# Weight maxima over the partitions by TensorE in place of GpSimd, and a stacked remainder in the second MLP product

### What is the reference?

```python
x = x + layernorm(attn(layernorm(x)))       # scores = x x^T, softmax, context: the first phase
x = x + layernorm(ffn(layernorm(x)))        # the second phase

# ffn, for each of 2 layers, windows of 128 rows, 8 heads of 64
h = shift_token(x)
q, k, v = split(h @ wqkv)                   # l2norm, scales, rotary
x = x + local_attention(q, k, v) @ wo
h = (shift_token(x) - mu) / sqrt(var + 1e-05) * lg + lb
a, g = split(h @ w1 + b1)                   # HID = 682 columns each
x = x + (a * gelu(g)) @ w2 + b2             # w2: 682 x 256
```

### What does the change do?

The maxima over the partitions, and the sum of the squares, leave GpSimd. TensorE transposes the 128 x 6 maxima into bank 7, VectorE takes the maximum of each of the 6 rows and spreads them on a diagonal, and TensorE multiplies that diagonal by a matrix of ones, so that every partition holds all six. A product with ones also sums the squares. The scales come one window later (14 in place of 13).

In the second MLP product the chunk of 42 rows takes two products in place of three. The low half of its hidden rows is put on partitions 64 to 105 beside the high half on 0 to 41, and the rows of w2 are loaded a second time at partition 64, so that one product of 128 rows gives high by high and low by high. All loads of w2 and wo now raise one semaphore.

```diff
+REST_PARTS = ((0, 0), (0, 1))
-W2_MAXIMA_AT, W1_MAXIMA_AT, SHARE_AT, SCALES_AT = 4, 6, 10, 13
+W2_MAXIMA_AT, W1_MAXIMA_AT, TOPS_AT, TURN_AT, SCALES_AT = 4, 6, 10, 12, 14
...
-                sp.dma_start(early.w2_f[0:REST, :, FULL, :], ...).then_inc(early.loaded_w2, 16)
+                for first_row in (0, SECOND_REST):
+                    sp.dma_start(early.w2_f[first_row:first_row + REST, :, FULL, :], ...).then_inc(early.loaded_w2, 16)
...
-            def share_tops():
-                pool.wait_ge(early.top_ready, 3)
-                nc.gpsimd.partition_all_reduce(early.top_all[:]..., early.top[:]..., P, RED_MAX).then_inc(early.top_shared, 1)
-                nc.gpsimd.partition_all_reduce(early.sq_all[:], early.top_sq[:], P, RED_ADD).then_inc(early.top_shared, 1)
...
-                    dve.wait_ge(early.loaded_w2, 16 * 3)
+                    dve.wait_ge(early.loaded_w2, 16 * (4 + LAYERS))
...
+            def highest_tops():
+                dve.wait_ge(early.top_turned, 1)
+                nc.vector.tensor_reduce(highest[:], ps[0:by_weight, 7, 0:P], AX.X, ALU.max).then_inc(early.tops, 1)
+                dve.wait_ge(early.tops, 3)
+                nc.vector.tensor_scalar(spread[:], ident_f[0:by_weight, 0:by_weight], highest[:], None, ALU.mult).then_inc(early.top_ready, 1)
...
             def scales():
                 dve.wait_ge(early.top_shared, 2)
+                nc.vector.tensor_copy(top_all[:].rearrange("p n l -> p (n l)"), ps[:, 6, 0:by_weight]).then_inc(early.tops, 1)
+                nc.vector.tensor_copy(early.sq_all[:], ps[:, 6, by_weight:by_weight + LAYERS]).then_inc(early.tops, 1)
+                dve.wait_ge(early.tops, 5)
...
+                def turn_tops():
+                    pe.wait_ge(early.top_ready, 3)
+                    nc.tensor.transpose(ps[0:by_weight, 7, 0:P], early.top[:].rearrange("p n l -> p (n l)"), ident_f[:]).then_inc(early.top_turned, 1)
+
+                def share_tops():
+                    pe.wait_ge(pool_consts, 2)
+                    pe.wait_ge(early.top_ready, 4)
+                    nc.tensor.matmul(ps[:, 6, 0:by_weight], ones[0:by_weight, :], spread[:], start=True, stop=True).then_inc(early.top_shared, 1)
+                    nc.tensor.matmul(ps[:, 6, by_weight:by_weight + LAYERS], ones[:], early.top_sq[:], start=True, stop=True).then_inc(early.top_shared, 1)
...
+                    elif i == TURN_AT:
+                        turn_tops()
+                    elif i == SCALES_AT:
+                        share_tops()
...
-                                for a, (hp, wp) in enumerate(PARTS):
+                                for a, (hp, wp) in enumerate(PARTS if c < FULL else REST_PARTS):
-                                                            start=(c == 0 and a == 0), stop=(c == HC - 1 and a == 2))
+                                                            start=(c == 0 and a == 0), stop=(c == HC - 1 and a == 1))
...
-                            nc.gpsimd.tensor_tensor(hid_hl[rows, 1, c, :], hid[rows, c, :], hid_hl[rows, 0, c, :], ALU.subtract).then_inc(hid_lo, 1)
+                            low = hid_hl[rows, 1, c, :] if c < FULL else hid_hl[SECOND_REST:SECOND_REST + REST, 0, c, :]
+                            nc.gpsimd.tensor_tensor(low, hid[rows, c, :], hid_hl[rows, 0, c, :], ALU.subtract).then_inc(hid_lo, 1)
+                            if c == FULL:
+                                pool.wait_ge(hid_lo, HC * (j + 1))
...
-                nc.gpsimd.memset(hid_hl[:, :, FULL, :], 0.0).then_inc(vk_cleared, 1)
+                nc.gpsimd.memset(hid_hl[:, 0, FULL, :], 0.0).then_inc(vk_cleared, 1)
```

More of the change, by code:

```diff
@@ L126, in __init__ @@
         self.w1_unit, self.w2_unit = sb("w1_unit", [P, LAYERS]), sb("w2_unit", [P, LAYERS])
-        self.cleared, self.loaded_bias, self.loaded_w2, self.loaded_wo = (sem(n) for n in (
-            "cleared", "loaded_bias", "loaded_w2", "loaded_wo"))
+        self.cleared, self.loaded_bias, self.loaded_w2 = (sem(n) for n in (
+            "cleared", "loaded_bias", "loaded_w2"))
         self.loaded_w1 = [sem(f"loaded_w1_{l}") for l in range(LAYERS)]
-        self.bias_done, self.w1_gained, self.maxima, self.tops, self.top_ready, self.top_shared = (sem(n) for n in (
-            "bias_done", "w1_gained", "maxima", "tops", "top_ready", "top_shared"))
+        self.bias_done, self.w1_gained, self.maxima, self.tops, self.top_ready, self.top_shared, self.top_turned = (sem(n) for n in (
+            "bias_done", "w1_gained", "maxima", "tops", "top_ready", "top_shared", "top_turned"))
         self.step, self.scale_ready = sem("step"), sem("scale_ready")
@@ L179, in phase_a @@
         zeros = sb("zeros", [LAYERS * B, D])
+        ones = sb("ones", [P, P])
+        by_weight = 3 * LAYERS
+        highest, spread = sb("highest", [by_weight, 1]), sb("spread", [by_weight, by_weight])
         ps = ctx.enter_context(nc.psum_tensor("a_ps", [P, 8, 512], F32))
@@ L220, in _ @@
                 sp.dma_start(x_ring[:, n % ring, :], x_v[:, n, :]).then_inc(ring_in[n % ring], 16)
-            sp.wait_ge(pool_consts, 1)
+            sp.wait_ge(pool_consts, 2)
             rows = BLOCKS_PER_BATCH * P
@@ L265, in early_weights @@
                     sp.dma_start(early.w2_f[:, l, 0:FULL, :], w["w2"][l, 0:FULL * P, :].rearrange("(c p) d -> p c d", p=P)).then_inc(early.loaded_w2, 16)
-                sp.dma_start(early.w2_f[0:REST, :, FULL, :], w["w2"][:, FULL * P:HID, :].rearrange("l p d -> p l d")).then_inc(early.loaded_w2, 16)
+                for first_row in (0, SECOND_REST):
+                    sp.dma_start(early.w2_f[first_row:first_row + REST, :, FULL, :], w["w2"][:, FULL * P:HID, :].rearrange("l p d -> p l d")).then_inc(early.loaded_w2, 16)
                 for l in range(LAYERS):
-                    sp.dma_start(early.wo_f[l], w["wo"][l].rearrange("(h p) d -> p h d", p=P)).then_inc(early.loaded_wo, 16)
+                    sp.dma_start(early.wo_f[l], w["wo"][l].rearrange("(h p) d -> p h d", p=P)).then_inc(early.loaded_w2, 16)
             for g in range(NW):
@@ L297, in _ @@
             nc.gpsimd.memset(zeros[:], 0.0).then_inc(pool_consts, 1)
+            nc.gpsimd.memset(ones[:], 1.0).then_inc(pool_consts, 1)
             nc.gpsimd.memset(early.b1_f[:, :, FULL:HC], 0.0).then_inc(early.cleared, 1)
-            pool.wait_ge(pool_consts, 1)
+            pool.wait_ge(pool_consts, 2)
             def clear_weights():
@@ L315, in scale_tables @@
                 nc.gpsimd.tensor_tensor(early.rot_part[k % 3], early.rot_part[k % 3], scale, ALU.mult).then_inc(early.rot_scaled, 1)
-            def share_tops():
-                pool.wait_ge(early.top_ready, 3)
-                nc.gpsimd.partition_all_reduce(early.top_all[:].rearrange("p n l -> p (n l)"), early.top[:].rearrange("p n l -> p (n l)"), P,
-                                               RED_MAX).then_inc(early.top_shared, 1)
-                nc.gpsimd.partition_all_reduce(early.sq_all[:], early.top_sq[:], P, RED_ADD).then_inc(early.top_shared, 1)
             def norm(n):
@@ L359, in _ @@
                         scale_tables(g - 1)
-                    if g == NW - WPB + SHARE_AT:
-                        share_tops()
         def shared_rows(g):
@@ L556, in _ @@
                     finish(g)
-                    if g == NW - WPB + SHARE_AT:
+                    if g == NW - WPB + TOPS_AT:
                         tops()
+                    if g == NW - WPB + TURN_AT:
+                        highest_tops()
                     if g == NW - WPB + SCALES_AT:
@@ L776, in _ @@
             def _(act):
-                act.wait_ge(early.loaded_wo, 16 * LAYERS)
+                act.wait_ge(early.loaded_w2, 16 * (4 + LAYERS))
                 for l in range(LAYERS):
```

### What does the profiler show before the change?

The page is one execution under the profiler, slowest core; times in us unless marked ns, Lnnn a source line. Parts: engine busy times, 40 slices in busy tenths (PEclk is TensorE's granted clock), DMA queues, the critical chain, the costliest instruction groups (busy, mean ns, idle before and its releaser), DMA issues. The chain is left out here.

```text
span 3043.9 us, 81674 instructions
## 1 busy us (share of the span) xinstructions
PE 2896.4 (95%) x25720; PEld 2508.8 (82%) x25720; DVE 2421.9 (80%) x6767; ACT 2044.8 (67%) x4648; POOL 2045.6 (67%) x2782
## 2 busy tenths in 40 slices
PE   7899999984999999999999999999999999999996
PEld 4767777773888888888888888888888888888885
DVE  7779898756778778777777877788888888888884
ACT  6234343504777777777777777777788787778874
POOL 0432323014777777777777777888888888888884
PEclk9999999987999999999999999999999999999998
DMA  1421212212111121111111111122222112222221
GB/s 40 143 83 39 74 35 70 91 55 75 53 50 50 52 58 50 54 50 48 51 54 55 50 55 50 50 59 61 66 57 62 55 55 59 64 61 59 60 53 44
DMA packets 274932, 179.01 MB, mean 59 GB/s; under 512 B 96014, under 2 KB 271090, under 8 KB 274802
## 3 DMA queue, kind: packets, MB, share of 16 engines
q1 hardware_dynamic: 274802, 177.34, 20.1%
HBM read 105.92 MB, written 54.54 MB: 53 GB/s over the span
## 5 line engine op out<-in xcount | busy, mean ns | idle before, releaser
L1177 ACT ACTIVATE b_front<-b_front,b_negmax 128x256 f32<-128x256 f32 x1024 | 507.8, 497 | 77.2 <-DVE b_negmax L1303 76.4
L1016 PE MATMUL b_ps<-b_wqkv,b_hT_hi 128*128 128x512 f32 x1536 | 497.1, 405 | 2.6 <-issue 1.5
L1091 PE MATMUL b_ps<-b_h2T,b_w 128*128 128x256 f16 x4224 | 474.2, 273 | 9.2 <-DMA b_h2T<-b_xh_hl 9.2
L1091 PEld LDWEIGHTS b_ps<-b_h2T,b_w 128*128 128x128 f16 x4224 | 414.2, 98 | 58.3 <-DMA b_h2T<-b_xh_hl 8.8
L1315 DVE TENSOR_SCALAR b_front<-b_front,b_rinv 128x256 f32<-128x256 f32 x1024 | 338.4, 393 | 9.1
L1016 PEld LDWEIGHTS b_ps<-b_wqkv,b_hT_hi 128*128 128x128 f32 x1536 | 283.1, 191 | 61.4 <-issue 2.2
L1303 DVE CUSTOM_DVE_ANT_0 b_front<-b_ps,b_mask,b_rn 128x256 f32<-128x256 f32 x768 | 317.7, 479 | 0.0
L1159 ACT COPY b_front<-b_ps 128x512 f32<-128x512 f32 x512 | 260.8, 593 | 80.3 <-PE b_ps L1032 80.3
L1016 PE MATMUL b_ps<-b_wqkv,b_hT_lo 128*128 128x512 f32 x768 | 305.9, 398 | 0.0
L1271 DVE TENSOR_TENSOR b_oT<-b_ps,b_oT 128x512 fp32r<-128x512 f32 x128 | 88.6, 692 | 262.6 <-ACT b_oT L1168 262.6
L1354 POOL TENSOR_TENSOR b_hid_hl<-b_front,b_hid_hl 128x256 f16<-128x256 f32 (+1 forms) x384 | 258.7, 674 | 31.0
(11 more groups left out here) (171 smaller groups left out, 7076.0 us busy)
## 6 DMA issues: line engine op xcount, KB each, us to landing
b_hx<-xs_dram SPq DMA_DIRECT2D x256, 64.0 KB, 1.9
b_rot<-rot_dram SPq DMA_DIRECT2D x128, 128.0 KB, 2.1
b_xr<-xs_dram SPq DMA_DIRECT2D x128, 128.0 KB, 2.1
xp_dram<-b_xp SPq DMA_DIRECT2D x128, 128.0 KB, 1.7
b_h<-xp_dram SPq DMA_DIRECT2D x256, 64.0 KB, 1.8
a_x_res<-in_L_attn_x_dram SPq DMA_DIRECT2D x64, 128.0 KB, 2.2
x_dram<-a_x SPq DMA_DIRECT2D x64, 128.0 KB, 1.7
xs_dram<-a_xo SPq DMA_DIRECT2D x64, 128.0 KB, 1.8
```

The costliest lines, as they stand in the source:

```text
L1016: last = nc.tensor.matmul(ps[:, bank, :], hT[:, k, :], wqkv[:, ds(layer(s), 1), part, k, bank * INNER:(bank + 1) * INNER], start=(k == 0 a ...
L1091: last = nc.tensor.matmul(ps[:, bank, half * 2 * P:(half + 1) * 2 * P], w1[:, ds(layer(2 * j), 1), wp, k, first:first + P], h2T[:, hp, k, ...
L1177: nc.scalar.activation(probs[:, h, :], probs[:, h, :], ACT.Exp, bias=negmax[:, h:h + 1], scale=-1.0, accum_out=rowsum[:, h:h + 1]).then_in ...
```

### What were the times without the change?

| what | value |
| --- | --- |
| median of 3 runs | 3042.15 us (3039.99 to 3045.44) |
| the profiled execution | 3045.73 us, its span 3043.9 us |
| TensorE busy | 2896.4 us, 95% |
| VectorE busy | 2421.9 us, 80% |
| ScalarE busy | 2044.8 us, 67% |
| GpSimd busy | 2045.6 us, 67% |
| mean granted TensorE clock | 0.982 |

### What did the forecast say?

Both gains were taken to lie on the path that sets the end, with TensorE busy 1799.18 of 1800 us in the loop. 3042.2 less 9.3 less 14.5 gave 3018.4 us; predicted 3018, range 3011 to 3026.

### Did it help?

New time over old: 0.9957, so close to no change.

The changed kernel takes 3031.09 us (median of 6 runs, 3028.83 to 3031.55), against 3042.42 us for the kernel before beside it. The ratio is 0.9957, with a 95% interval from 0.9945 to 0.9969, so about 11 us less. I had forecast 3018 us, 24 less. The profiled execution took 3031.55 us with a span of 3029.7 us; the mean granted clock was 0.984, before it 0.982.

The account below looks back on a forecast made before the run.

Parts of the forecast that it names:

- The tail of the first phase: End of the first phase: reductions moved to TensorE free GpSimd, so the next stage starts at 681.7 us, saving 9.3 us.
- A product takes 0.114 us: Second MLP product: 36 products take 4.09 us a pair, 0.114 us each; two fewer over 64 pairs save 14.5 us.
- Should come off in full: Steady loop: all 14.5 us is saved, TensorE being busy 1799.18 of 1800 us, other engines about a fifth to spare.
- added wait is on its own previous work: GpSimd's subtraction in the second MLP product: same size, other rows, waiting only on its own earlier work; no cost entered.
- The way to the other side: Denser steady loop granted 1.5% less clock: its 2300 us lose 35 us, time about 3053 us; chance of slower 0.02.

### Why was the prediction right in direction and wrong in size?

The forecast was 3018 us, 24 us less than before; the kernel took 3031.09 us, 11 us less (ratio 0.9957, interval 0.9945 to 0.9969). **Main cause of the outcome:** of two savings the first came in full and the second mostly did not. The reductions over the partitions left GpSimd, which starts the second phase 10.6 us earlier. The two products saved in each pair were to bring 14.5 us and brought about 4. The largest single reason is that the stacked form makes GpSimd wait for its own write, and this delay moves a large GpSimd multiply onto VectorE's work in the second layer: with that multiply replaced by a small instruction a pair of windows takes 35.25 us there in place of 35.49, and the kernel 3024.67 us, 6 us less. The other 4 of the 10 us that are missing are gone in small pieces, told below, most of them without a cause shown.

- *The tail of the first phase, said to save 9.3 us: right.* VectorE's stall behind GpSimd fell from 13.32 to 0.92 us, and the next stage started at 680.36 us in place of 690.93. With the maxima alone moved, the kernel took 3034.90 us against 3044.17 (ratio 0.9970, interval 0.9959 to 0.9981), 9 us less. The reasoning held too: the stall does not come off in full, since VectorE had made up part of its backlog by the time that TensorE was done.
- *A product takes 0.114 us, so two a pair are 0.227 us: slightly high.* The group of 36 lasted 4.09 us and that of 34 lasts 3.88; from the group's start to the next group's start the gain is 218 ns. For 64 pairs that is 14.0 us.
- *"Should come off in full", as TensorE was busy for 1799 of 1800 us and the others had a fifth to spare: this is the step that failed.* The fifth was an average over two layers: in the second, before the change, VectorE was busy for 597 and GpSimd for 603 of 700 us, a seventh to spare. In the first layer it is nearly true: a pair went from 35.42 to 35.25 us, 0.17 of 0.22. In the second it went from 35.42 up to 35.49. With 34 products but without GpSimd's wait (a part of the computation left out) a pair there takes 35.29 us and the kernel 3025.40 us, ratio 0.9941: against the kernel with the maxima alone (0.9970) cutting the products is worth 0.0029 of the time, 9 us. The other 5 of the 14 us go in small pieces: 0.05 us a pair in the first layer, 0.09 in the second, 32 pairs each, 4.5 us together, and the rest elsewhere. The 0.05 us, which the second layer has too, lie in TensorE's projections and scores; why they grow was not followed up. The other 0.04 us of the second layer are gone when the multiply of the keys is made small, so they seem to belong to the same collision, which was there before the change (749 ns).
- *GpSimd's "added wait is on its own previous work", taken as free: wrong, and this is the largest single piece of the miss.* The wait is 0.22 us a pair. Between 34 products without it (0.9941) and with it (0.9957) lie 0.0016 of the time, 5 us; the intervals of the two overlap, but their times do not, and 32 pairs at 0.2 us more are 6 us. With 36 products, the wait alone took a pair of the second layer from 35.42 to 35.52 us, so it is not only that TensorE comes earlier to the same waits. What the wait does is to start GpSimd's multiply of the keys (1.04 us, 128x512) later; VectorE's first normalisation then stands still for nearly all of it, 1027 ns in place of 749. With the same wait but a small instruction of about the same length (1.09 us) in place of that multiply (the keys' scaling left out), the normalisation took 354 ns, a pair 35.25 us in both layers, and the kernel 3024.67 us.
- *The way to the other side, a lower granted clock in a denser loop: did not happen.* The clock was 1.00 over the stretch from 1000 to 2800 us, before and after.

The path from VectorE's delay to TensorE goes over the probabilities that VectorE normalises. TensorE's transposes of them take 3.80 us a pair in the second layer in place of 3.68, and its products with v, which need ScalarE's copies of the transposes, 3.91 us in place of 3.80 (each from the start of one product to the start of the next). Together that is the 0.24 us by which a pair takes longer there than in the first layer, and with the small instruction both are back at 3.68 and 3.80. TensorE's loads for the products with v waited 9.2 us for those copies in 700 us of the second layer, before 3.4 us, with the small instruction 3.3.

Why the first layer is spared was not tried. Two things differ there: VectorE and GpSimd have less to do (558 and 557 of 700 us, against 598 and 601 with the output's normalisation), and the multiply lies further ahead, so that the normalisation which meets it grows from 375 to 526 ns only.

By the Trainium skill, page "SBUF — State Buffer", section "Who interferes with whom", a `tensor_scalar` of VectorE can run in a mode with two ports, and then it and a GpSimd instruction exclude each other: whichever is first keeps the shared pair for its whole length. The trace agrees for the multiplies: the normalisation ends about 0.15 us after the multiply (in one step of the second layer, 2497.01 + 1.04 = 2498.05 us for the multiply and 2497.18 + 1.02 = 2498.20 us for the normalisation). The trace differs for GpSimd's powers, as the last section tells.

By the Trainium skill, page "GPSIMD Engine Reference", section "Instruction dispatch", consecutive GpSimd instructions are no barrier between its cores, and one that reads partitions which another core wrote in the instruction ahead needs a wait on that one's completion. The stacked form, whose low half crosses from rows 0 to 41 to rows 64 to 105, has a wait, and the aligned form has none; no run here shows what happens without it. The GpSimd instruction behind the wait is the sum for the queries, which by the kernel's code neither reads nor writes the hidden rows, so whether a wait is needed at this place stays open.

### What carries over to other kernels?

Price a saving on the busiest engine per stage, not over the loop: before the change the second layer ran at the same 35.42 us a pair as the first, but with VectorE 44 us and GpSimd 51 us busier in 700, and it gave the saving back. A wait added to an engine off the critical path is a shift of everything behind it, so look at what its large instructions will lie beside: 0.22 us of wait cost VectorE 0.28 us more. A few maxima over the partitions are cheap on TensorE (a transposition, a maximum, a diagonal, a product with ones: each under 0.4 us in the timeline) where GpSimd's two reductions held VectorE up for 13 us and the next stage for 10.6.

### What did the runs show of the hardware that was not expected?

- The same 128x256 normalisation of VectorE took 347 ns alone and up to 1027 ns beside GpSimd's 128x512 multiply, growing with the part of the multiply still to run: in the kernel before 375 ns when it began 0.93 us behind the multiply's start and 749 ns at 0.44 us, in the changed kernel 526 ns at 0.66 us and 1027 ns at 0.16 us. In the last three it ended 0.15 us after the multiply. VectorE was halted, not slowed. GpSimd's 128x256 addition does the same: in the changed kernel's second layer the 20 normalisations that began 0.06 to 0.08 us behind it took 819 to 825 ns, and the 20 that began 0.18 us or more ahead of it 346 to 350 ns.
- GpSimd's powers do not halt it. In the second layer of the kernel with the small instruction, 66 normalisations lay wholly within the power of 128x4 (1.0 to 1.15 us) and took 349 ns on average, and 93 lay within the power of 128x8 (1.6 to 2.0 us) and took 350. How long a GpSimd instruction lasts does not tell whether it is in VectorE's way; how much data it moves may, which no run here tried.
- GpSimd's two reductions over the partitions are shown as 0.40 and 0.48 us, but ahead of the first it was idle for 5.80 us and behind the second for 7.67 us, and the profile names nothing that it waited for ("issue"). The busy time of such an instruction says little of what it costs. By the Trainium skill, page "GPSIMD Engine Reference", section "Instruction dispatch", the first call of newly loaded code takes about 6 us with nothing shown for it; of the 5.80 us ahead of the first reduction 0.9 us passed before VectorE had written the last of the maxima and squares, and the 4.9 us left are somewhat below that. No run here shows whether code was loaded there.
